# Moving the transposes of the next expert rows within a slot's step of a mixture-of-experts stage

### What does this kernel compute?

```
def _swiglu(x, wg, wu, wd):
    return jax.nn.silu(x @ wg.T) * (x @ wu.T) @ wd.T
shared_out = _swiglu(x, shared_gate, shared_up, shared_down)
logits = x @ gate_w.T
top_id = jnp.argmax(logits, axis=-1)
score = jax.nn.sigmoid(jnp.max(logits, axis=-1))
xs = x * score[:, None]
def body(acc, ws):
    wg, wu, wd, e = ws
    xe = jnp.where((top_id == e)[:, None], xs, 0.0)
    return (acc + _swiglu(xe, wg, wu, wd), None)
routed_out, _ = jax.lax.scan(body, acc0, (r_gate, r_up, r_down, jnp.arange(E)))
return (shared_out + routed_out)
```

### What does the change do?

The transposes of the rows of slot t+2 move from the end of slot step t, behind the down product of slot t-1, to a place between its gate and its up product, directly behind the transposes of the hidden activations of slot t-1. Nothing else is edited: the fetches, stores, copies and all waits stay as they are. The rows of slots 0 and 1 are still transposed at the end of step 5.

```
                 if before is not None:
                     slot_hidden_turned(before)
+                if slot_step(g) is not None and slot_step(g) + 2 < SLOT_TILES:
+                    slot_turned(slot_step(g) + 2)
                 if g == 0:
                     logits(2)
                     turned(3)
                 if g < GROUPS:
                     one_of(g, 1, up_bank(g), up_done)
...
                 if before is not None:
                     slot_down(before)
...
                 if g == SHARED_EARLY - 1:
                     slot_turned(0)
                     slot_turned(1)
-                if SHARED_EARLY <= g and slot_step(g) is not None and slot_step(g) + 2 < SLOT_TILES:
-                    slot_turned(slot_step(g) + 2)
                 if slot_step(g) is not None:
                     l1_weights_tensor(pe, slot_step(g))
```

### What does the profiler show before the change?

The page is one execution under the profiler, slowest core; times in us unless marked ns, Lnnn a source line. Parts: engine busy times, 40 slices in busy tenths (PEclk is TensorE's granted clock), DMA queues, the critical chain, the costliest instruction groups (busy, mean ns, idle before and its releaser), DMA issues.

```text
span 469.3 us, 9105 instructions
## 1 busy us (share of the span) xinstructions
PE 368.3 (78%) x3351; PEld 274.4 (58%) x3352; DVE 284.1 (61%) x814; ACT 235.4 (50%) x509; POOL 141.0 (30%) x185
## 2 busy tenths in 40 slices
PE   8788877687899979999999976376102366899996
PEld 7566654565788845444567953255102245799995
DVE  3878897783646212222322388989999758256542
ACT  4347656476665111222221047847967585666551
POOL 4387867583310700000000463500100003124210
PEclk9999999698999999999999988759555559999999
DMA  8971001692052240111110254000000000000002
GB/s 266 377 288 35 21 19 35 269 424 119 2 231 73 89 151 11 37 45 47 45 35 22 57 168 173 3 1 1 1 0 1 5 1 1 0 2 1 1 24 84
DMA packets 18943, 37.16 MB, mean 79 GB/s; under 512 B 2472, under 2 KB 15348, under 8 KB 17492
## 3 DMA queue, kind: packets, MB, share of 16 engines
q1 hardware_dynamic: 17972, 34.10, 20.6%
q0 software_dynamic: 928, 2.49, 1.7%
HBM read 29.24 MB, written 5.90 MB: 75 GB/s over the span
## 4 chain that ended last, share of the span: by engine, by line
PE 41%; DVE 20%; ACT 13%; POOL 11%; issue 9%; DMA 3%; SPq 1%; DVEq 0%; POOLq 0%; ACTq 0%
PE psum L1521 9%; PE psum L1523 6%; PE psum L2719 5%; PE psum L2752 4%; POOL expert_rows L1463 2%; PE psum L2758 2%; PE psum L1561 2%; ACT experts L1954 2%; DMA maskf<-in_mask 2%; PE psum L2736 1%; PE psum L1578 1%; POOL front L1470 1%; POOL experts L636 1%; PE psum L1021 1%; ACT ring L1091 1%
## 5 line engine op out<-in xcount | busy, mean ns | idle before, releaser
L1521 PE MATMUL psum<-experts,ring 128*64 x128 | 44.7, 492 | 0.6 <-ACT ring L1670 0.6
L1522 PE MATMUL psum<-experts,ring 128*64 128x512 f32 (+1 forms) x128 | 44.7, 492 | 0.0
L1470 POOL DMA_INDIRECT front<-expert_results,slot_of x10 | 9.5, 947 | 101.2 <-DMA expert_results<-ring 98.4
L1323 DVE TENSOR_TENSOR ring<-ring,psum 128x512 f32<-128x512 f32 x13 | 8.9, 687 | 49.2 <-PE psum L1522 33.0
L1561 PE MATMUL psum<-front,shared 128*128 128x256 f32 (+1 forms) x160 | 34.6, 370 | 0.0
L2719 PE MATMUL psum<-experts 128*128 128x256 f32 (+1 forms) x120 | 27.5, 372 | 4.6 <-ACT experts L2782 4.6
L1561 PEld LDWEIGHTS psum<-front,shared 128*128 128x128 f32 x160 | 29.2, 190 | 3.1
L1521 PEld LDWEIGHTS psum<-experts,ring 128*64 128x64 f32 x128 | 16.2, 136 | 21.1 <-issue 17.6
L1523 PE MATMUL psum<-experts,ring 128*128 x80 | 27.7, 487 | 0.0
L706 PE MATMUL psum<-experts,ring 128*128 128x256 f32 x108 | 25.0, 381 | 2.7 <-DVE ring L461 2.3
L2719 PEld LDWEIGHTS psum<-experts 128*128 128x128 f32 x120 | 21.8, 190 | 7.6 <-ACT experts L2782 5.4
(11 more groups left out here) (393 smaller groups left out, 1050.0 us busy)
## 6 DMA issues: line engine op xcount, KB each, us to landing
experts<-in_experts SPq DMA_DIRECT2D x8, 1536.0 KB, 12.1
experts<-in_x SPq DMA_DIRECT2D x9, 384.0 KB, 9.2
expert_rows<-zeros SPq DMA_DIRECT2D x1, 1664.0 KB, 14.4
ring<-expert_rows SPq DMA_DIRECT2D x26, 64.0 KB, 2.3
shared<-in_shared SPq DMA_DIRECT2D x1, 1536.0 KB, 17.8
experts<-in_ffn_q SPq DMA_DIRECT2D x1, 1536.0 KB, 6.3
experts<-in_ffn_s SPq DMA_DIRECT2D x1, 1536.0 KB, 9.6
front<-ring SPq DMA_DIRECT2D x20, 64.0 KB
```

The source lines that it names most:

```text
L1470: nc.gpsimd.indirect_dma_start(moved[0:n, t, :], None, ys_dram, bass.IndirectOffsetOnAxis(ap=slot_of[0:n, t:t + 1], axis=0)).then_inc(rows ...
L1521: nc.tensor.matmul(out[0:HALF, :], rows[:, 0:HALF], slot_w(t, block, k, n), **flags)
L1522: return nc.tensor.matmul(out[HALF:P, :], rows[:, HALF:P], own_w(t, block, k, n), **flags)
```

### How long did it take before?

| quantity | value |
|---|---|
| time, median of 3 | 472.64 us (472.1 to 473.37) |
| profiled execution, its own time | 471.15 us |
| its span in the trace | 469.3 us |
| mean granted TensorE clock | 0.898 |
| PE busy | 368.3 us (78%) |
| DVE, ACT, POOL busy | 284.1, 235.4, 141.0 us |
| gate, up and down products of slots with own weights (L1521, L1522) | 44.7 us busy each, 0.6 us idle before |
| same of the other slots (L1523) | 27.7 us busy, no idle |
| transposes of hidden activations (L1578) | 8.2 us busy |
| transposes of the expert rows (L1570) | 5.5 us busy, 1.9 us idle before, DMA |

### What was expected?

The prediction took TensorE to bound the slot steps, and a loop through the late fetch to add nine times 2.2 us (19.8 us), less 0.5 us from steps 0 and 1: 472.6 + 19.3, about 492 us, range 487 to 498.

### Did it help?

Run time went up by 6.8%.

The changed kernel takes 505.32 us (median of 4, 503.51 to 507.35) against 472.37 us for the kernel before, also over 4 runs: a ratio of 1.0677, 95% interval 1.0632 to 1.0721. The span of the profiled execution is 503.7 us against 469.3, so 34.4 us longer. One correction to the description of the kernel before: each of the two transfers of a fetch or a store carries 64 KB.

A forecast was written before the change was run, and what follows sets the result against it.

The forecast's parts named there:

- That the end would move by the slot steps' loss, and which steps: Slot steps 2 to 10 lose nine times 2.2 us, 19.8 us; TensorE's work behind has no slack, so the end moves fully.
- The loop: Slot steps: copy, store, fetch, landing, pair, up, down, next copy take 8.6 us against 6.41, 2.2 us more.
- The rest of the step at its old durations: Behind the wait in a slot step: 0.4 us for the pair, 3.7 us from up product to copy, as before.
- The sum: Slot step loop: 4.5 us copy to landing, 0.4 us pair, 3.7 us up product to copy, in all 8.6 us.
- The gain of grouping: Pair joined to the four hidden transposes: one change between products and transposes spared, estimated 0.25 us in a step.
- The bounds: Whole kernel: range 487 to 498 us around 492, with chances 0.03 faster, 0.02 within 0.3%, 0.95 slower.
- the only rival named: Rows land before the new place asks; only spared changes remain, 11 times 0.25 us: 469.9 us; chance of faster 0.03.

### Why was the prediction wrong?

The main cause of the 33 us is a wait for rows that the kernel fetches too late for their new place, and the fall of TensorE's clock to half behind it. Between the copies of slots 0 and 9 lie nine slot steps. They took 56.89 us before and 90.24 us after (186.94 to 277.18), which is 33.4 of the 34.4 us by which the span grew. With five unread products in each step that fill the wait, the clock stayed at its full level and the same nine steps took 77.38 us (187.80 to 265.18). So the late fetch by itself costs 20.5 us, and the lower clock 12.9 us more. With each fetch issued a step earlier, the changed order took 471.13 us, a ratio of 0.9967 to the kernel before.

**That the end would move by the slot steps' loss, and which steps: right.** The forecast was that slot steps 2 to 10 would lose time, since the rows of slots 2 and 3 are fetched before the first store, and that the loss would reach the end in full. The profile has nine waits of 2.56 to 1.87 us in front of the pair of transposes, 20.2 us in all, and 1.9 us at the first slots as before.

**The loop: right, in mechanism and in size.** The prediction had a loop of copy, store, fetch, landing, pair, up and down product of 8.6 us, against a step of 6.41 us, with 4.5 us from copy to landing and 2.3 us for a transfer. The chain of the changed kernel has 4.46 us from copy to pair, in which the transfer takes 2.19 us from the end of its issue. The Trainium skill, DMA: Bandwidth & Descriptors, in its section on the anatomy of one DMA, gives a transfer that GpSimd issues a fixed part of about 2.0 us that does not scale with size. The 2.19 us of this transfer of 64 KB, which SyncE issued, lies near it. With the wait filled, and so at the full clock, the nine steps took 8.60 us each on average and the kernel 493.46 us, near the 492 us forecast.

**The rest of the step at its old durations: wrong, and this is the step that failed.** The sum took 0.4 us for the pair and 3.7 us from up product to copy from the trace of the kernel before, where TensorE never waited in the slots and the clock was 1.00. It priced the idle time as a wait and not as a cause of slower work behind it. The changed kernel has the pair and most of the up product at 0.50 to 0.53 of the clock, which is the level of 1.2 GHz (a stretch's start and end in us, its length, TensorE busy and number of instructions, granted clock, DMA share, GB/s):

```profile
199.60:201.81 2.21, 0.00 (x0) 0.99 0.32 85
201.81:205.30 3.49, 3.48 (x10) 0.52 0.02 5
```

From the start of the pair to the next copy it takes 5.60 us (191.75 to 197.35) where the run with the filled wait takes 4.08 (192.65 to 196.73). That is 1.5 us in this step. Over the whole step the first eight differ by 1.5 to 1.7 us each between the two runs, 12.9 us together, and the ninth by less than 0.1. The ninth step is a control inside the changed kernel. Its wait was 1.87 us long, the pair kept its 0.44 us and the clock its full level, and the step took 8.44 us (268.74 to 277.18) instead of 10.1 to 10.4:

```profile
270.76:273.23 2.47, 0.60 (x5) 1.00 0.30 80
273.23:277.18 3.95, 3.95 (x15) 1.00 0.00 0
```

So it is not the waiting as such that slows the products: they are slow where the clock is low. Traffic does not do it either, as the slow products of the first step ran with a DMA share of 0.00.

By the Trainium skill, TensorE: Matmul & The Clock Gate, in the section on how the oscillation bites in real kernels, a loop whose tile waits for a transfer each time starts every tile at the lower clock and pays for the change again in each. The trace agrees for eight of the nine steps, at 1.5 to 1.7 us a step, and the filled wait takes it away. The waits of the page's example are about 3 to 5 us long; here the clock fell at waits of 2.15 to 2.56 us.

**The gain of grouping: right in kind, too large in size.** The prediction held that joining the pair to the hidden transposes spares one change between products and transposes, by an estimate of 0.25 us for which it named no row, in each of 11 steps: 2.8 us. With the rows in time, six of nine steps gave 0.30 us and three gave nothing, 1.7 us over the nine. From the pair of slot 1 to the copy of slot 12, which takes in all 11 moved pairs, the stretch fell from 89.13 to 87.72 us, so the whole gain is 1.4 us. The kernel was 0.33% faster (interval 0.05% to 0.61%). The six steps are those in which the products beside the transposes use half of the array's columns; there the pair costs 0.52 us in the old place and 0.22 in the new. In the three others the gate and up products use all of them, and in the last of these the pair costs 0.21 us in the old place and 0.22 in the new. What in the array makes that difference no run here shows.

**The bounds: too narrow.** The range of 487 to 498 us left room for small errors of the loop, and the only rival named was one that made the kernel faster. A second effect of the same wait had no place in either.

### What carries over to other kernels?

Before an instruction is moved forward in an in-order queue, look up when its data land in the present trace, and follow the issue of that transfer back to what releases it: here the fetch stood behind a store that waited for the step before, and a move of some 3 us closed a loop through two transfers. A new recurring wait of TensorE is to be priced twice, once as the wait and once as the work behind it at half clock, here 2.3 us and, in eight of nine steps, 1.6 us. The second price came here with waits of 2.15 to 2.56 us and not with the one of 1.87 us. Where an issuing engine's program puts a prefetch behind a store's wait, issue the prefetch first: alone it changed nothing here (472.99 us), but it is what makes the later reordering a gain of some 0.3% instead of a loss of 6.8%. That gain is small beside the scatter of the runs.

### What did the runs show of the hardware?

The clock fell to half at the end of idle stretches of TensorE of 2.15 to 2.56 us that came once in a step, behind the four hidden transposes, and stayed there for about 3.3 us. It did not fall at the last, of 1.87 us, nor at those of 1.06 and 0.86 us at the first slots. Filling the stretch with products that nobody reads made the kernel 12 us faster than leaving it idle (493.46 us against 505.32), although they were pure extra work. One float32 product of 128x128 by 128x256 is two entries in the records and takes 0.432 us, not 0.216. Joining a pair of transposes to four others saved 0.30 us in a step where the products beside them use half of the array's columns, and nothing in three steps whose gate and up products use all of them.
